# A two-layer transformer on one core: who adds a residual, extra products in TensorE's waits, and the tick at which the last tail starts

### Which function is being tuned?

```python
x = x + 0.5 * ffn0(layernorm(x))          # "first network": f = 0
x = x + linear_attention(layernorm(x))    # chunks of 64 tokens, 16 heads
x = x + 0.5 * ffn0(layernorm(x))          # "first network": f = 1
x = x + 0.5 * ffn1(layernorm(x))          # routed low-rank experts
x = x + softmax_attention(layernorm(x))   # causal, 16 heads of 16
x = x + 0.5 * ffn1(layernorm(x))

def ffn0(x):                              # xr, xk: mixes of x and x one token before
    r = sigmoid(xr @ W_r.T)
    return r * (square(relu(xk @ W_k.T)) @ W_v.T)
```

### Which lines change?

Four things are changed. The residual of the first network moves from VectorE to GpSimd as a plain add; the factor 0.25 goes into the weight `wv0` (m == 2) when it is copied at the start. The function `spare` is new: it issues products of the mask with itself (128x128 by 128x512, bf16) into the bank that the next `f_take` will use, whose content is not read. It is called ahead of certain waits of the first front (b = 0) and of the last tails (b = 7). The last tails start at ticks 1120 and 1128 in place of 1134 and 1137. `SPARE_STEPS` is 0, so the call in the core never runs.

```diff
+                    elif m == 2:
+                        last = nc.vector.tensor_scalar(w[:].rearrange("p k c -> p (k c)"), ps(m), 0.25, None, ALU.mult)
...
         G_AT = [FT * (b + 3) + 0 for b in range(NB - 2)] + [1014, 1134]
         G_AT = [(at, at + 3) for at in G_AT]
+        G_AT[-1] = (1120, 1128)
+        SPARE_LN = {(0, 0): 10, (0, 1): 14, (0, 2): 10, (1, 3): 8, (1, 4): 8}
+        SPARE_MIX = (8, 6)
+        SPARE_TAIL = (8, 6, 8)
+        SPARE_STEPS = 0
...
+                def spare(count):
+                    n = len(ftab)
+                    if n >= 3:
+                        nc.tensor.wait_ge(f_free[n % 3], n // 3)
+                    for _ in range(count):
+                        mm(ps(5 + n % 3), maskneg[:, 0:P], maskneg[:], start=True, stop=True)
+
                 def ln_pe(q, b, n, src):
                     yield from idle(3)
+                    if b == 0 and q < NC and (q, n) in SPARE_LN:
+                        spare(SPARE_LN[q, n])
+                    if q >= NC and b == NB - 1:
+                        spare(SPARE_TAIL[1])
                     nc.tensor.wait_ge(s["xn"][q], 4 * norms(q, b, n) + 4)
...
                     def gate(h):
+                        if b == 0 and c == 0 and h == 0:
+                            spare(SPARE_MIX[f])
                         nc.tensor.wait_ge(s["mix"][c], 8 * b + 4 * f + 2)
...
                     yield from idle(8)
+                    if q >= NC and b == NB - 1:
+                        spare(SPARE_TAIL[2])
                     nc.tensor.wait_ge(s["es"][q], 17 * b + 17)
...
                 def tail_pe(q, b):
                     c = q - NC
                     yield from idle(4)
+                    if b == NB - 1:
+                        spare(SPARE_TAIL[0])
                     nc.tensor.wait_ge(s["gy"][c], 16 * b + 16)
...
                         nc.vector.scalar_tensor_tensor(out=tv, in0=tv, scalar=1.0, in1=f_bank(c, b, "o", f, p), op0=ALU.add,
                                                        op1=ALU.mult).then_inc(f_freed(c, b, "o", f, p), 1)
-                        f_gone(nc.vector, c, b, "o", f, p)
-                        xs = xq(c)[:, 2 * p:2 * p + 2]
-                        nc.vector.scalar_tensor_tensor(out=xs, in0=th[:, p], scalar=0.25, in1=xs, op0=ALU.mult,
-                                                       op1=ALU.add).then_inc(s["xu"][c], 1)
                         yield
...
-                    yield from idle(8)
+                    yield from idle(6)
+                    for p in range(2):
+                        f_gone(nc.gpsimd, c, b, "o", f, p)
+                        xs = xq(c)[:, 2 * p:2 * p + 2]
+                        nc.gpsimd.tensor_tensor(xs, xs, th[:, p], ALU.add).then_inc(s["xu"][c], 1)
+                        yield
```

More of the change, by code:

```diff
@@ L824, in core_pe @@
                         tscore(u + 1)
+                        if u >= NU * NB - SPARE_STEPS:
+                            spare(1)
                     if part == 1 and u % 2 == 0 and 2 <= u < NU * NB + 1:
```

### Where does the old version spend its time?

How to read it: one execution, slowest core, us unless ns; L and a number is a source line. 1 busy time by engine, 2 the same in 40 slices (tenths; PEclk the granted TensorE clock), 3 DMA queues, 4 the chain that set the end, 5 groups by cost and what they waited for, 6 DMA issues and landing times.

```text
span 2853.1 us, 45542 instructions
## 1 busy us (share of the span) xinstructions
PE 2595.9 (91%) x15278; PEld 1723.8 (60%) x15278; DVE 1841.9 (65%) x5524; ACT 1228.5 (43%) x2805; POOL 747.9 (26%) x1285
## 2 busy tenths in 40 slices
PE   5875899989999999999999999999999999998996
PEld 4663566556656666566655666566665666655644
DVE  4454666776667667676676766776667766776642
ACT  2321244454444444444444444454444444444452
POOL 2421222223222232223322232222222233221111
PEclk8996899999999999999999999999999999999998
DMA  2024013411334112422145113332134221343311
GB/s 61 1 68 119 18 24 75 128 39 30 72 88 108 41 43 64 130 64 58 24 110 131 37 32 72 94 102 54 29 79 124 55 58 36 103 112 74 80 31 48
DMA packets 135248, 193.93 MB, mean 68 GB/s; under 512 B 46239, under 2 KB 108014, under 8 KB 124654
## 3 DMA queue, kind: packets, MB, share of 16 engines
q1 hardware_dynamic: 133440, 190.89, 26.4%
q10 hardware_dynamic: 1582, 0.13, 0.0%
HBM read 122.29 MB, written 67.63 MB: 67 GB/s over the span
## 4 chain that ended last, share of the span: by engine, by line
PE 71%; DVE 16%; issue 2%; ACT 2%; POOL 1%; DMA 1%; SPq 0%; DVEq 0%; ACTq 0%; POOLq 0%
PE bank L798 10%; PE bank L817 9%; PE bank L783 9%; PE bank L620 4%; PE bank L711 4%; DVE bank L1137 4%; PE bank L551 4%; PE bank L569 4%; PE bank L600 3%; PE bank L560 3%; PE bank L725 3%; PE bank L530 3%; PE bank L712 2%; PE bank L655 2%; PE bank L768 2%
## 5 line engine op out<-in xcount | busy, mean ns | idle before, releaser
L1343 ACT ACTIVATE pexp<-bank 128x512 f32<-128x512 f32 (+3 forms) x1536 | 677.3, 499 | 575.4 <-PE bank L798 575.2
L1137 DVE CUSTOM_DVE_ANT_0 bank<-bank,maskneg 128x256 f32<-128x256 f32 (+3 forms) x1024 | 484.1, 511 | 263.0 <-PE bank L783 258.9
L798 PE MATMUL bank<-stq,stk 128*128 128x512 f32 (+3 forms) x1536 | 547.5, 427 | 30.9 <-ACT pexp L1343 24.1
L783 PE MATMUL bank<-stk,stq 128*128 128x512 f32 (+3 forms) x1536 | 506.4, 394 | 62.5 <-DVE mxa L1137 24.6
L798 PEld LDWEIGHTS bank<-stq,stk 128*128 128x128 f32 x1536 | 267.9, 195 | 320.1 <-ACT pexp L1343 190.5
L1140 DVE TENSOR_REDUCE mxa<-bank 128x1 f32<-128x512 f32 x512 | 345.8, 683 | 146.5 <-PE bank L783 142.3
L1497 POOL TENSOR_SCALAR_AFFINE_SELECT pexp<-pexp 128x256 f32<-128x256 f32 x512 | 212.4, 422 | 763.6 <-ACT pexp L1343 763.4
L783 PEld LDWEIGHTS bank<-stk,stq 128*128 128x128 f32 x1536 | 281.5, 198 | 174.4 <-issue 136.0
L817 PE MATMUL bank<-pexp,vsm 128*32 128x512 f32 (+3 forms) x3072 | 343.8, 521 | 20.1 <-POOL pexp L1497 19.9
L1409 POOL TENSOR_SCALAR_AFFINE_SELECT arena<-arena 128x512 f32<-128x512 f32 x128 | 78.2, 634 | 393.4 <-ACT arena L1245 393.3
L530 PE MATMUL bank<-ident,arena 128*128 128x128 f32 x768 | 117.9, 301 | 46.7 <-DVE arena L861 42.6
(11 more groups left out here) (186 smaller groups left out, 4051.6 us busy)
## 6 DMA issues: line engine op xcount, KB each, us to landing
stq<-q_halves SPq DMA_DIRECT2D x128, 256.0 KB
arena<-rope_table SPq DMA_DIRECT2D x16, 1024.0 KB
q_halves<-arena SPq DMA_DIRECT2D x32, 512.0 KB, 2.8
k_halves<-arena SPq DMA_DIRECT2D x32, 512.0 KB, 2.9
stk<-k_halves SPq DMA_DIRECT2D x64, 256.0 KB
stk<-k_halves SPq DMA_DIRECT2D x128, 128.0 KB
v_rows<-arena SPq DMA_DIRECT2D x16, 544.0 KB, 4.1
vsm<-v_rows SPq DMA_DIRECT2D x16, 544.0 KB, 3.8
```

What stands on the lines that cost most here:

```text
L783: last = mm(bk[:, col:col + n], stq[b_][:, h % 2, qb * P:(qb + 1) * P], stk[b_][:, h % 2, k0:k0 + n], start=True, stop=True)
L798: mm(ps(j)[:, 0:n], stk[b_][:, j, kb * P:(kb + 1) * P], stq[b_][:, j, (c + 1) * CH - n:(c + 1) * CH], start=True, stop=True).then_inc(s["t ...
L1137: last = nc.vector.tensor_tensor_reduce(out=sc, in0=sc, in1=maskneg[:, CH - n:CH], scale=1.0, scalar=LOWEST, op0=ALU.add, op1=ALU.max, acc ...
L1343: nc.scalar.activation(pexp[:, u % NPX, j, 0:n], ps(j)[:, 0:n], ACT.Exp, scale=DK ** -0.5).then_inc(s["exp_done"], 1)
```

### How long did it take before?

| what | value |
|---|---|
| median of the timed runs | 2860.79 us (2854.37 to 2863.7) |
| profiled execution, its own time | 2854.86 us |
| profiled execution, span | 2853.1 us |
| mean granted TensorE clock | 0.946 |
| TensorE busy (products) | 2595.9 us, 91% |
| VectorE busy | 1841.9 us, 65% |
| ScalarE busy | 1228.5 us, 43% |
| GpSimd busy | 747.9 us, 26% |

### What happened to the run time?

The edit hardly moved the run time (-0.48%).

| | before | changed |
|---|---|---|
| median of 9 runs | 2856.26 us | 2845.06 us |
| lowest to highest | 2851.06 to 2863.7 us | 2838.42 to 2851.39 us |
| profiled execution, its own time | 2854.86 us | 2846.89 us |
| span | 2853.1 us | 2845.2 us |
| mean granted clock | 0.946 | 0.952 |

The ratio is 0.9952, 95% interval 0.9939 to 0.9965: 13.7 us faster, give or take 4. The medians in the table differ by 11.2 us, which lies in that interval. The profiled execution of before was one of its faster ones, so the two traces differ by only 7.9 us.

A forecast was written before the change was run, and what follows sets the result against it. It took the chain to be bare in the first front and last tail, with TensorE 95% busy in the middle. From 2861 us, -6 (spare products), -7 (tails) and 0 (residual) gave 2848 us, 2834 to 2864 us in 8 cases of 10.

The forecast's parts named there:

- neither engine is the bound in the middle, net 0: Middle: TensorE busy 95%, so moving the residual's add from VectorE to GpSimd was to change the time by net 0.
- GpSimd's add of 512 columns takes about 1.2 us: Residual on GpSimd: 2366 ns for 1024 columns, so about 1.2 us for 512, 76 us in all.
- The rival, in which this is bare 32 times for 38 us: Middle: GpSimd's add bare ahead of 32 layer norms, 38 us, giving 2886 us; slower by over 0.3% had chance 0.12.
- the first front's spare products give 6 us: First front: full clock saves 3.4 us at 50 to 60 us, 2.2 us at 240 to 250 us; counted -6 us.
- the last tails give 10 us less 3: Last tails: starting the first chunk earlier saves 6.8 and 2.9 us, -10 us, about 3 us given back; net -7 us.
- The 3 us that the first chunk's work was to cost inside the core: Core's last units, TensorE about 85% busy: the first chunk's transposes, projections and spare products give back about 3 us.

### Why the prediction's total was right and three of its steps were not

The forecast was 2848 us, 13 us under the 2861 us that it started from; measured were 2845.06 us and a gain of 13.7 us (ratio 0.9952, interval 0.9939 to 0.9965). The total is right by luck: errors that cancel. It came from another part of the change than forecast.

**The main cause is VectorE's freed time.** Moving the first network's residual, 64 adds of 700 ns, from VectorE to GpSimd carries the gain: alone it gave a ratio of 0.9941 (0.9919 to 0.9963), and the changed kernel with the residual back on VectorE had 0.9990 (0.9980 to 0.9999), which leaves 0.9962, or 11 us, to the residual. That it is VectorE's time, and not the place of the add, was shown from both sides by experiments. With the add on GpSimd and an idle 686 ns on VectorE in its old place the gain fell to 0.9987 (0.9977 to 0.9998); with no residual on any engine it was 0.9963 (0.9949 to 0.9976).

**Step "neither engine is the bound in the middle, net 0": wrong.** It was argued from busy shares: TensorE 95% in the middle, VectorE 65% over the span. But of the chain of work that ended last VectorE held 16%, and the profile's page showed it. The engines meet in program order: behind the residual on VectorE stood the core's maxima and a small sum, behind that sum on GpSimd a power and a causal mask, and TensorE waited for the mask. Its wait in that place was 2.38 us before, 1.71 us in the changed kernel, and 2.39 us with the idle work on VectorE; it comes in five of the eight sequences, which makes 3.3 us. Over 400 to 2700 us TensorE was idle 128.2 us before and 123.3 us changed. The Trainium skill, "PSUM — Partial Sum Buffer", section "Engine vs sequencer instructions", has the queues of ScalarE, VectorE and GpSimd as strict first in, first out, and matmuls starting in program order; the trace agrees, as GpSimd's mask starts at 1260.22 us, behind the power that GpSimd began at 1259.22 us.

**How much of it is idle time, and what stays open.** From 400 to 2700 us the profiled executions with the residual or idle work on VectorE have TensorE idle for 127.6 to 130.3 us, those with nothing in its place for 122.7 to 123.3 us: 4 to 8 us less. The timed runs agree: with the residual moved alone, with no residual work, and with the residual left out for a short copy, the time at full clock (span times mean granted clock, an estimate) fell by 5, 6 and 8 us. The rest of the gain lies in the granted clock, and it is less certain: moving the residual alone took 10 us off the low clock's part, leaving its work out 6 us, with the short copy none. That accounts, by this estimate, for the short copy's kernel, which as a whole came to only 0.9976 (0.9963 to 0.9990). Why the clock followed in two of these kernels and not in the third was not isolated. Single executions differ as well: between the first attention rows and the last, the kernel with the earlier ticks alone fell 3.7 us behind the kernel before, with the same work there.

**Step "GpSimd's add of 512 columns takes about 1.2 us": right.** It takes 1.273 us. The rival, in which this is bare 32 times for 38 us, is refuted: VectorE waited for the add twice, 2.8 us in all, and both times in the first front, where the prediction had it bare.

**Step "the first front's spare products give 6 us": the size is within the timing's error, the mechanism failed for the stretches it named.** The count was made as if the clock would be full at 50 to 60 us and at 240 to 250 us; it went from 0.50 to 0.56 and from 0.78 to 0.85. In the first of these stretches 14 spare products stand at the head of the wait and end 5.82 us before TensorE gets work again, so that the eight 512-column products behind them took 6.13 us against 6.11 us. The clock did rise from 0.63 to 0.90 at 20 to 30 us and from 0.69 to 0.93 at 30 to 40 us, and by the next layer norm the changed kernel was 1.4 us ahead (47.83 against 49.22 us). Alone the spare products gave 0.9982 (0.9969 to 0.9995), which is 1.4 to 8.9 us, and in the traces the first attention rows came 2 to 3 us sooner. The Trainium skill, "TensorE: Matmul & The Clock Gate", section "Part 1: The HAM clock gate", says that the throttled clock of 1.2 GHz is the default of an idle array and that activity releases it; the trace agrees in both, as the clock rose to 0.90 where spare products were added at 20 to 30 us, and the products behind the 5.82 us of idleness ran at the low level.

**Step "the last tails give 10 us less 3": wrong.** The 10 us were a difference of two ends, 6.8 us, and 2.9 us, half of the projections that stood between, with both chunks taken to start together at 2804.47 us. They didn't: the eight transposes of that row are the first chunk's alone, the 5.70 us of projections behind them are the first chunk's too, and the second chunk started at 2812.69 us, 13.3 us after the last attention rows. With the earlier ticks alone it started 11.2 us after them, only 2.1 us sooner, because TensorE takes the chunks' work in program order and the first chunk's transposes, which wait for its layer norm, now stand ahead of the second chunk's. And it then needed 41.3 us in place of 36.9 us. Three ticks apart, the chunks had filled each other's layer norm waits (0.42 and 1.60 us were left); eight ticks apart, 5.71 and 5.87 us were bare, and the clock over the second chunk was 0.71 in place of 0.82. So the end came 2.3 us later after the last attention rows (56.0 against 53.7 us), and the ratio was 0.9995 (0.9985 to 1.0004). This is read from the traces; earlier ticks with the old distance of three were not run. In the changed kernel the second chunk starts 14.6 us after the rows, with eight spare products of 3.62 us at the low clock ahead of it, and needs 35.9 us at a clock of 0.89; without the tails' spare products the whole kernel took as long (2845.3 against 2845.06 us). The 3 us that the first chunk's work was to cost inside the core weren't paid as thought either: it began only behind the core's last product.

### What carries over to other kernels?

Where engines run in program order and are coupled at many points, an engine that is 65% busy can still be in the chain: see whether it is in the chain, not only how busy it is, and test what its time is worth by putting idle work of the same length back. Before a saving is computed from two chunks' rows, count whose rows they are, and look at which of the waits the other chunk's work is filling: chunks moved apart can lose more in bare waits than the earlier start gives. Filler work at the head of a wait did not, in the two waits looked at, spare the products behind it the low clock; look at the idle time between the filler's end and the next real product, and at the clock of the products after it.

### What did the runs show of the hardware?

A GpSimd add of 128x512 fp32 takes 1262 to 1287 ns over 64 of them, beside 700 ns on VectorE. After 14 spare products in 3.18 us and then 5.82 us of idleness, TensorE's next eight transposes took 1.97 us, at the low level of 1.2 GHz (granted clock 0.56 from 50 to 60 us); after 8 spare products in 1.89 us and 3.90 us of idleness the eight transposes took 1.09 us, at full clock, but the products behind them still fell to the low level: eight of them took 6.64 us, against 6.62 us without spare products. So in this wait the clock was still up when the engine came back, and the low clock came a little later all the same. The lines of this second wait, from the changed kernel's first front:

```profile
229.42 1.89 PE L536 MATMUL bank<-maskneg 128*128 128x512 bf16 x8
235.20 1.09 PE L548 MATMUL bank<-ident,arena 128*128 128x128 f32 x8 [3.90 <-DVE arena L887]
237.07 6.64 PE L747 MATMUL bank<-xnT,wq 128*128 128x512 f32 x8 [0.77 <-ACT xnT L1184]
```

Small delays cross engines: 0.7 us of VectorE's time was 0.67 us of TensorE's wait in each of five places (2.38 against 1.71 us), by way of a small sum on VectorE and a power (1.04 us) and a mask (0.41 us) on GpSimd.
